# Attention sweep of a graph transformer: an adjacency tile in four transfers and a run's logits in eight

## What was changed

An adjacency tile is loaded by four transfers of 256 columns each, in place of one of 1024; the semaphore counts that the mask waits for are multiplied by four. The logits of a run come in eight transfers, each of one head and a quarter of the window, one a step at steps 4 to 11 of the run before and behind the adjacency tile of the step, in place of one transfer at step 0 ahead of it. The first run's logits, issued by ScalarE, are cut in the same way but issued together.

```diff
--- before.py
+++ after.py
@@ -36,6 +36,7 @@
 HP = 2
 PAIRS = H // HP
 ADJ_RING = 3
+PIECE = 256
 
 
 MASKS_BEFORE = 33
@@ -118,12 +119,14 @@
         if T >= ADJ_RING:
 
             sp.wait_ge(self.mask_ready, T - ADJ_RING + 1)
-        sp.dma_start(self.adjr[:, u, :], self.adj_w[T // self.NT, :, T % self.NT, :]).then_inc(self.adj_in[u], 16)
+        for part in range(WB // PIECE):
+            cols = slice(part * PIECE, (part + 1) * PIECE)
+            sp.dma_start(self.adjr[:, u, cols], self.adj_w[T // self.NT, :, T % self.NT, cols]).then_inc(self.adj_in[u], 16)
 
     def make(self, dve, T, mask, ident):
 
         w, t, u = T // self.NT, T % self.NT, T % ADJ_RING
-        dve.wait_ge(self.adj_in[u], 16 * (T // ADJ_RING + 1))
+        dve.wait_ge(self.adj_in[u], 16 * (WB // PIECE) * (T // ADJ_RING + 1))
         if w * WT <= t < (w + 1) * WT:
             diag = self.adjr[:, u, (t - w * WT) * P:(t - w * WT + 1) * P]
             self.nc.vector.tensor_tensor(diag, diag, ident, ALU.add).then_inc(self.diag_done, 1)
@@ -324,8 +327,12 @@
                     for b in range(NB):
                         if b == FIRST_LEFT:
                             act.wait_ge(lt_out, 16 * H)
-                            act.dma_start(left[:, 0, :, :], left_t[0:HP, 0:WB].partition_broadcast(P)
-                                          ).then_inc(left_in[0], 16)
+                            n = WB // LEFT_PARTS
+                            for hh in range(HP):
+                                for part in range(LEFT_PARTS):
+                                    cols = slice(part * n, (part + 1) * n)
+                                    act.dma_start(left[:, 0, hh, cols], left_t[hh, cols].partition_broadcast(P)
+                                                  ).then_inc(left_in[0], 16)
                         act.wait_ge(val_ready, b + 1)
                         for g in range(2):
                             op = nc.scalar.activation(parts(b, g, 0), val[:, b % 2, :, g, :, :], ACT.Copy)
@@ -515,6 +522,7 @@
 BOTH_STEPS = (1, 3, 5, 7, 10, 12, 14, 17, 19, 21, 23, 26, 28, 30)
 SIDE_RING = 3
 SEL_RING = 3
+LEFT_FROM, LEFT_PARTS = 4, 4
 
 TAKE_AT = 2
 SUM_AT = (5, 6, 7, 8)
@@ -586,13 +594,15 @@
         with nc.Block() as block:
             @block.sync
             def _(sp):
-                def load_left(run):
+                def load_left(run, hh, part):
                     if run >= 2:
 
                         sp.wait_ge(sel_ready, (run - 1) * STEPS)
                     pair, w = run % PAIRS, run // PAIRS
-                    rows = left_t[pair * HP:(pair + 1) * HP, w * WB:(w + 1) * WB]
-                    sp.dma_start(left[:, run % 2, :, :], rows.partition_broadcast(P)).then_inc(left_in[run % 2], 16)
+                    n = WB // LEFT_PARTS
+                    row = left_t[pair * HP + hh, w * WB + part * n:w * WB + (part + 1) * n]
+                    sp.dma_start(left[:, run % 2, hh, part * n:(part + 1) * n], row.partition_broadcast(P)
+                                 ).then_inc(left_in[run % 2], 16)
 
                 def store_rows(w):
                     sp.wait_ge(silu_ready, w + 1)
@@ -601,11 +611,11 @@
 
                 sp.dma_start(arow[:, :], bias.partition_broadcast(P)).then_inc(arow_in, 16)
                 for run, w, pair, k, step in steps():
-                    if k == 0 and run + 1 < RUNS:
-                        load_left(run + 1)
                     T = MASKS_BEFORE + step + ADJ_RING - 1
                     if T < masks.total:
                         masks.load(sp, T)
+                    if LEFT_FROM <= k < LEFT_FROM + HP * LEFT_PARTS and run + 1 < RUNS:
+                        load_left(run + 1, *divmod(k - LEFT_FROM, LEFT_PARTS))
                     if w > 0 and pair == 0 and k == STEPS - 1:
                         store_rows(w - 1)
                 store_rows(NW - 1)
@@ -636,7 +646,7 @@
 
                         act.wait_ge(sel_ready, step - SIDE_RING + 1)
                     if k == 0:
-                        act.wait_ge(left_in[run % 2], 16 * (run // 2 + 1))
+                        act.wait_ge(left_in[run % 2], 16 * HP * LEFT_PARTS * (run // 2 + 1))
                     for j in range(HP * ST):
                         if j not in sides_on_vector(k, w == NW - 1):
                             hh, t = j // ST, k * ST + j % ST
@@ -710,7 +720,7 @@
                 def work_out_sides(run, k, step):
                     nonlocal own_sides
                     if k == 0:
-                        dve.wait_ge(left_in[run % 2], 16 * (run // 2 + 1))
+                        dve.wait_ge(left_in[run % 2], 16 * HP * LEFT_PARTS * (run // 2 + 1))
                     for j in sides_on_vector(k, run // PAIRS == NW - 1):
                         hh = j // ST
                         h = run % PAIRS * HP + hh
```

## What the kernel has to compute

```python
h = (x_tan @ W.T).reshape(n, H, D)                 # n = 8192, H = 4, D = 32
e_l = jnp.einsum('nhd,hd->nh', h, a_l)
e_r = jnp.einsum('nhd,hd->nh', h, a_r)
logits = jax.nn.leaky_relu(e_l[:, None, :] + e_r[None, :, :], negative_slope=0.2)
mask = (adj + jnp.eye(n) > 0)[:, :, None]
attn = jax.nn.softmax(jnp.where(mask, logits, NEG_INF), axis=1)
out = jnp.einsum('ijh,jhd->ihd', attn, h).reshape(n, -1)
```

## Baseline

| | |
|---|---|
| time, median of 3 runs | 2579.12 us (2578.82 to 2582.7) |
| time of the profiled execution | 2592.28 us |
| its span, slowest core (7) | 2590.6 us |
| spans of all cores | 2560.1 to 2590.6 us |
| busy, share of the span | PE 87%, DVE 87%, ACT 71%, POOL 12% |
| main DMA queue | 108618 packets, 339.45 MB, 43.1% of 16 engines |

### Profiler output for the unedited kernel

One profiled execution on the slowest core, in us unless ns is written; L12 is line 12 of the kernel. 1 busy time (PEld: TensorE's weight loads), 2 busy tenths in 40 slices (PEclk: granted clock), 3 DMA queues, 4 the chain that ended last, 5 costly groups with the idle time before them and its releaser, 6 DMA issues. The chain is left out here.

```text
span 2590.6 us, 65319 instructions; the slowest of 8 cores (2560.1 to 2590.6 us)
## 1 busy us (share of the span) xinstructions
PE 2248.7 (87%) x28051; PEld 1964.6 (76%) x28051; DVE 2262.9 (87%) x3512; ACT 1844.5 (71%) x2627; POOL 320.3 (12%) x343
## 2 busy tenths in 40 slices
PE   4198988988989989899899998893699999969999
PEld 4198988988979989888899997892566666644455
DVE  6899999998999999899999899995799999974355
ACT  4498988988889879898898886773466666642111
POOL 0000000000000000000000000000277777720000
PEclk8599999999999999999998799995599999989888
DMA  8666656556556555565664665204000000049400
GB/s 236 165 191 179 194 166 182 179 175 185 173 171 192 172 169 183 177 181 170 183 195 157 180 177 158 90 2 148 1 1 1 1 1 1 1 139 317 128 5 5
DMA packets 111628, 345.43 MB, mean 133 GB/s; under 512 B 11157, under 2 KB 21653, under 8 KB 110058
## 3 DMA queue, kind: packets, MB, share of 16 engines
q1 hardware_dynamic: 108618, 339.45, 43.1%
q10 hardware_dynamic: 2720, 1.79, 0.4%
HBM read 336.35 MB, written 4.85 MB: 132 GB/s over the span
## 5 line engine op out<-in xcount | busy, mean ns | idle before, releaser
L644 ACT ACTIVATE att_side<-gat_left,gat_right 128x1024 int8<-128x1024 f32 x1276 | 1353.1, 1140 | 191.8 <-DVE att_sel L733 189.0
L752 PE MATMUL att_ps_v<-gat_vals,att_sel 128*128 128x132 f16 x16384 | 1172.8, 225 | 193.4 <-DVE att_sel L733 166.0
L752 PEld LDWEIGHTS att_ps_v<-gat_vals,att_sel 128*128 128x128 fp8e4 x16384 | 1022.8, 99 | 230.6 <-DVE att_sel L733 195.6
L760 PE MATMUL att_ps_v<-gat_vals,gat_mask 128*128 128x132 f16 x8192 | 714.4, 223 | 0.0
L733 DVE TENSOR_TENSOR att_sel<-att_side,gat_mask 128x1024 uint32<-128x1024 uint32 x512 | 627.1, 1225 | 22.8 <-PE att_ps_v L760 3.7
L717 DVE TENSOR_SCALAR att_side<-gat_left,att_neg_right 128x1024 uint8<-128x1024 f32 x772 | 554.4, 746 | 0.0
L760 PEld LDWEIGHTS att_ps_v<-gat_vals,gat_mask 128*128 128x128 fp8e4 x8192 | 549.6, 98 | 0.0
L132 DVE TENSOR_SCALAR gat_mask<-gat_adjr 128x1024 uint8<-128x1024 f32 x512 | 351.7, 687 | 72.5 <-DMA gat_adjr<-in_adj_w_dram 70.1
L884 POOL MEMSET ssm_ident<- 128x128 f32 x1 | 0.2, 204 | 1769.5 <-POOLq L586 1769.5
L1266 DVE SCALAR_TENSOR_TENSOR scan_cv<-scan_raw,ssm_cw,scan_cv 128x512 f32<-128x512 f32 x144 | 149.2, 1036 | 9.8 <-ACT scan_raw L1184 7.9
L1664 ACT ACTIVATE gnn_th<-gnn_ps_h 128x512 f32<-128x512 f32 (+1 forms) x48 | 28.6, 596 | 126.4 <-PE gnn_ps_h L1869 126.3
(11 more groups left out here) (289 smaller groups left out, 2323.5 us busy)
## 6 DMA issues: line engine op xcount, KB each, us to landing
gat_adjr<-in_adj_w_dram SPq DMA_DIRECT2D x512, 512.0 KB, 3.9
gnn_adjr<-in_adj_own_dram SPq DMA_DIRECT2D x16, 2048.0 KB, 17.7
gat_left<-left_t SPq DMA_DIRECT2D x15, 1024.0 KB, 10.5
gat_mask<-in_x_dram SPq DMA_DIRECT2D x4, 1024.0 KB, 12.7
att_d<-att_att SPq DMA_DIRECT2D x8, 512.0 KB, 6.0
rows_xr<-in_x_dram SPq DMA_DIRECT2D x4, 1024.0 KB, 13.4
gnn_w<-in_w_t_dram SPq DMA_DIRECT2D x2, 1364.0 KB
gat_left<-left_t ACTq DMA_DIRECT2D x1, 1024.0 KB, 10.8
```

What stands on the lines that cost most here:

```text
L644: op = nc.scalar.activation(side[:, step % SIDE_RING, hh, j % ST, :], left[:, run % 2, hh, :], ACT.Sign, bias=right[:, t, h:h + 1])
L752: nc.tensor.matmul(ps[:, b, hh * HC:(hh + 1) * HC], sel[:, step % SEL_RING, hh, i, b * P:(b + 1) * P].bitcast(F8), vals[:, k * ST + i, pai ...
L760: return nc.tensor.matmul(ps[:, b, HP * HC:COLS].rearrange("p (h x) -> p h x", h=HP), masks.place(mask, w * NT + t).squeeze(1)[:, b * P:(b ...
```

## A guess before measuring

The prediction took VectorE to set the pace in the attention sweep, with 61.9 us of waits for adjacency tiles; less 8, about 54 us come off. It predicted 2525 us, 2508 to 2558, faster 0.88.

## Timing with the edit

Run time went down by 2.6%.

The kernel with the change took 2508.06 us (median of 4, 2506.3 to 2527.5) against 2580.13 us before on the same chip: ratio 0.9737, 95% interval 0.9688 to 0.9785, 72.1 us less at the medians. Run again on another chip it took 2513.32 us against 2576.62 us, ratio 0.976 (0.9686 to 0.9835), 63.3 us less. In some executions of every kernel the cores of one die show a lower granted clock and the time is some per cent longer; the medians are of all executions, the ratios and their intervals leave those out.

The account below looks back on a forecast made before the run.

Parts of the forecast that it names:

- VectorE no longer waits for a tile queued behind the logits: Attention sweep: mask making's waits for adjacency tiles behind 1024 KB of logits, 61.9 us in all, should nearly all go.
- eight pieces behind eight tiles: Attention sweep: with logits cut into eight pieces behind eight tiles, no adjacency tile stands behind more than 128 KB of them.
- that 6 us of the stalls were hidden already: Sweep, 1400 to 1500 us: TensorE busy 98.10 of 100, so two or three stalls are hidden already, about 6 us.
- The loss of clock elsewhere: A denser TensorE may lose some clock elsewhere; no separate size given.
- the stalls, by the core they were read from: Attention sweep: waits put at 57.6 and 4.3 us in 15 places, 61.9 us in all, nearly all to go.
- The preparation growing by a few us: Preparation: packets shrink from 4 KB to 1 KB, so the 12.6 us of waiting for tiles may grow by a few.
- Four issues: Tile loads: four issues at some 328 ns in place of one, 1.3 us of a 3.2 us step, which fits.
- The way to the other side: Sweep: 1 KB packets costing over twice a quarter of a 4 KB one end near 2690 us; slower 0.07.

## Afterwards

### Why the prediction was right, and where its steps missed

The forecast was 2525 us, faster, within 2508 to 2558; the time was 2508.06 us, 0.06 us inside the low edge of that, and 2513.32 us on another chip. The mechanism was right; that the first of these times fell inside the range at all was in part luck, since two terms of the sum missed on the same side.

**The main cause, as forecast: VectorE no longer waits for a tile queued behind the logits.** In the attention sweep VectorE sets the pace. Once a run, 15 times, it stood for an adjacency tile that was issued 0.6 us behind a transfer of 1024 KB of logits. On core 0, which is read in both traces because its clock was not among the lowered ones, these waits were 1.8 to 6.9 us each (4.4 on average), 66.7 us in all before and 2.7 us with the change, and the sweep fell from 1630.1 to 1565.3 us, 64.8 us. With the logits' pieces alone and the tiles whole the kernel took 2499.38 us against 2576.44 us (ratio 0.9675); with the tiles' pieces alone it took 2592.37 us.

**What it is about the logits transfer: not its size, but where it stands.** The forecast spoke of eight pieces behind eight tiles, so that no tile stands behind more than 128 KB; it did not part the cut from the place. With tiles whole and the eight pieces issued together at step 0 ahead of the tile the kernel took 2580.64 us, ratio 0.9975 (0.9946 to 1.0004) to the kernel before. With tiles whole and the logits in one transfer at step 4, behind the tile, it took 2512.47 us, ratio 0.9701 (0.96 to 0.9802). The arithmetic goes by a stall of the kernel before (core 7), SyncE's issues:

```profile
412.93 0.38 SPq L595 DMA_DIRECT2D gat_left<-left_t  x1
413.53 26.70 SPq L121 DMA_DIRECT2D gat_adjr<-in_adj_w_dram  x8
```

The tile's mask started at 426.04 us, 12.5 us after the tile's issue, and was wanted 7.6 us after it; 4.9 us short. With the whole transfer at step 4 the tile behind the logits was issued 2.2 us after them and its mask was due 12.0 us later, since VectorE joins the sums of the last run in between; the waits were 0 to 8 us in the whole sweep. With it at step 22, without such steps, the tile was due 7.6 us after its issue and came after 11.0 us, and the kernel took 2538.26 us. The pieces of 128 KB need no such steps: with tiles whole and a piece at each of the steps 4 to 11, core 0 waited for no tile in the whole sweep, though the tiles issued behind the last pieces were wanted only 7.5 to 8.2 us after their issue, with no sums between. The Trainium skill, "DMA: Bandwidth & Descriptors", section "Queues, rings and completion order", says that each transfer engine consumes its descriptors in ring order; by that rule a tile waits for what was issued ahead of it, and these times agree.

**Missed step: that 6 us of the stalls were hidden already.** The forecast took this off its sum because of TensorE, busy 98.10 us of 100 at a clock of 0.80 between 1400 and 1500 us. VectorE's waits on the same core (7) in the sweep's last stretch speak otherwise; the profile before, 1300 to 1560 us (us in total, times, longest):

```profile
DVE gat_mask L132 <- DMA gat_adjr<-in_adj_w_dram: 11.2, 3, 5.1
DVE att_sel L733 <- PE att_ps_v L760: 3.4, 6, 0.8
```

VectorE, which sets the pace, stood 11.2 us there for tiles and only 3.4 us for TensorE. A busy TensorE hides nothing if VectorE doesn't wait for it. From before to after, core 7's waits for tiles fell by 60.0 us and its sweep by 64.0, so nothing of them was hidden. The loss of clock elsewhere that the forecast also allowed for didn't come: over 118 to 1690 us core 0 had 0.97 before and 0.99 after.

**Mis-sized: the stalls, by the core they were read from.** The forecast took 61.9 us from core 7, the slowest, which had the smallest waits of the eight; the others had 62.3 to 69.8 us. 66.7 us of waits with nothing hidden, less 2.7 that stayed and 3.3 of later start, is 60.7 us, and core 0 ended 2564.4 - 2503.6 = 60.8 us sooner. The forecast's sum was 54. The medians differ by 72.1 us on one chip and 63.3 us on the other; what the former has beyond the balance of a core can't be given to a cause by these traces: the cores' spans lie 30 us apart in the profiled execution before and 14 us after. One part of such a spread is seen: the sweep less its waits took 1580 us on cores 4 and 5 before, at a clock of 0.94 and 0.93 in the sweep, against 1563 to 1564 us on cores 0 to 3, at 0.97 and 0.98.

**The preparation growing by a few us: right, and it is the tiles' pieces.** The median of the cores' starts of the sweep went from 118.2 to 123.2 us; it was 118.1 with the logits' pieces alone and 123.5 with the tiles' pieces alone. Over all kernels measured it was 118.1 to 121.0 us with whole tiles and 122.9 to 123.5 us with tiles in pieces. The waits for tiles in the preparation grew from 15.3 to 17.9 us, as the mean of the cores. In the first 60 us, when masks are made as fast as tiles come, core 0 loads at 236 GB/s before and at 222 with the change, with a DMA share of 0.80 and 0.81.

**SyncE's issues: fit, but cost more than said.** Four issues were put at 1.3 us. They take 1.9 us, and 0.43 us more with a piece of logits; the timeline of SyncE after:

```profile
431.38 1.85 SPq L124 DMA_DIRECT2D gat_adjr<-in_adj_w_dram  x4
433.27 0.43 SPq L604 DMA_DIRECT2D gat_left<-left_t  x1
434.14 1.94 SPq L124 DMA_DIRECT2D gat_adjr<-in_adj_w_dram  x4
```

That is 2.3 us of a step of 2.5 or 3.2 us: little is left.

**The way to the other side didn't come.** The forecast's way to a slower kernel wanted a 1 KB packet to cost over twice a quarter of a 4 KB one. In the stretch of 300 to 400 us on core 0 at 185 GB/s the engines were busy 0.57 with whole tiles (logits whole at step 4) and 0.69 at 184 GB/s with the change: 1.2 times as much for the same bytes. Over 118 to 1690 us it was 0.55 and 0.64, also near 1.2 times. The Trainium skill, "DMA: Bandwidth & Descriptors", section "Bandwidth", advises to batch transfers to 1 MiB or more, from loads that GpSimd issued on a single core; the share here agrees in direction, and the whole transfer at step 4 shows that a large one can stay whole if it is placed well.

So the change is two parts of unlike worth. Moving the logits behind the tiles, a piece a step, gives all of the gain. Cutting the tiles costs 11 us (5 to 18) where the logits stay whole at step 0, by the ratio 1.0044 (1.0019 to 1.0069) of the kernel with that part alone. What it costs beside the spread logits is less sure: the kernel with the change took 2508.06 and 2513.32 us against 2499.38 us with the logits' pieces alone, not measured side by side and with intervals of the ratios that overlap.

### What to carry to other kernels

When a paced engine stalls once a period, look for the large transfer issued just ahead of the small one it waits for, and compare two times: from issue to landing, and from issue to when it is wanted. Move the large transfer behind the small one and into steps with slack first; cut it only if no place has enough, and spread the pieces, since pieces issued together ahead of the tile left 57 of 66 us of the waits of a core. Leave the small, regular transfers whole, and take a stall's size from all cores, with the waits of the pacing engine (not another's busy share) saying what is hidden.

### What the runs showed of the hardware

- 1 KB rows load the transfer engines 1.2 times as much as 4 KB rows for the same bytes (0.69 at 184 GB/s against 0.57 at 185), and in the first 60 us of the preparation the rate fell from 236 to 222 GB/s on core 0 and from 239 to 222 in the median of the cores. The Trainium skill, "DMA: Bandwidth & Descriptors", section "Specifications", puts the least transfer for line rate at 512 B; here 1 KB was not yet as good as 4 KB, and the measurement decides.
- Tiles behind 1024 KB of logits on one queue came late by the order of issue: 12.5 us after their issue when issued 0.6 us behind the logits, 11.0 us when 2.5 us behind, against a median of 3.9 us over all tiles.
- After a stall of VectorE TensorE had a lower clock. Core 0 before, around its stall of 4.87 us at 425.6 to 430.4 us:

```profile
424.00:429.00 5.00, 5.00 (x88) 4.88 (x85) 1.52 (x2) 5.00 (x6) 0.00 (x0) 1.00 0.98 252
429.00:434.00 5.00, 1.28 (x20) 1.05 (x19) 3.54 (x5) 2.26 (x3) 0.00 (x0) 1.00 0.71 267
434.00:439.00 5.00, 5.00 (x62) 5.00 (x60) 4.93 (x7) 5.00 (x5) 0.00 (x0) 0.66 0.59 176
```

TensorE was busy 1.28 us of 5 at a granted clock of 1.00 (2.4 GHz), and in the next 5 us, busy throughout, it had 0.66, a mix of that and the lower level, 1.2 GHz. Over 118 to 1690 us core 0's clock rose from 0.97 to 0.99 with the change. No time is put down to it on this core, whose sweep less its waits is 1563.4 us before and 1562.6 after.
